# One-hots built by one 128x1024 comparison with row numbers in PSUM, and gram products in one PSUM bank

### Which function is being tuned?

```python
e = jnp.stack([tbl_0[ids[:, 0]], ..., tbl_25[ids[:, 25]]], axis=1)      # 2048 x 26 x 128
combined = jnp.concatenate([e, r_dense_x[:, None, :]], axis=1)
interact = jnp.einsum('bfd,bgd->bfg', combined, combined)
z = interact[:, _TRIU_I, _TRIU_J]                                       # 351 pairs a sample
h = jnp.concatenate([z, r_dense_x], axis=1)                             # 479
h = jnp.maximum(h @ W_top1 + b_top1, 0.0)                               # 512
h = jnp.maximum(h @ W_top2 + b_top2, 0.0)                               # 256
y = h @ W_top3
```

### What was edited?

Row numbers move from SBUF to PSUM. The four comparisons of a ring place, each of one index row with a row number given as a per-partition scalar, become one instruction with two tensor operands: the indices of two tables (int16, in SBUF, read twice) and the row numbers (float32, in PSUM, each read 512 times in a row). PSUM has no room for that beside the two gram banks, so one of those goes, and a gram group waits until the group before it has been copied out.

```diff
-        row_no = sb("row_no", [P, KT])
...
-        gram_ps = [ps(f"gram_ps{b}", [P, BANK]) for b in range(2)]
+        gram_ps = ps("gram_ps", [P, BANK])
+
+        row_no = ps("row_no", [P, KT])
...
-                pe.wait_ge(gram_evac[n % 2], GRS // 2 * i + n // 2 + 1)
-                out = gram_ps[n % 2][:, 0:GRAM_Q * FIELDS].rearrange("p (k f) -> p k f", k=GRAM_Q)
+                pe.wait_ge(gram_evac, GRS * i + n + 1)
+                out = gram_ps[:, 0:GRAM_Q * FIELDS].rearrange("p (k f) -> p k f", k=GRAM_Q)
...
-                for k, t in product(range(KD), range(2)):
-                    made = nc.vector.tensor_scalar(onehot[:, step % RING, k, t, :], ids_bc[:, 2 * p + t, :],
-                                                   row_no[:, d * KD + k:d * KD + k + 1], None, ALU.is_equal)
-                made.then_inc(onehot_made, 1)
+                nc.vector.tensor_tensor(
+                    onehot[:, step % RING].rearrange("p k t n -> p k (t n)"),
+                    ids_bc[:, 2 * p:2 * p + 2, :].rearrange("p t n -> p (t n)").unsqueeze(1).to_broadcast(
+                        [P, KD, 2 * NCOL]),
+                    row_no[:, d * KD:(d + 1) * KD].unsqueeze(2).to_broadcast([P, KD, 2 * NCOL]),
+                    ALU.is_equal).then_inc(onehot_made, 1)
...
-                    for b in range(2):
-                        dve.wait_ge(gram_evac[b], GRS // 2 * i + (s + 1) * GR // 2 + 1)
+                    dve.wait_ge(gram_evac, GRS * i + (s + 1) * GR + 1)
...
-            for b in range(2):
-                nc.vector.memset(gram_ps[b][:], 0.0).then_inc(pads_ready, 1)
+            nc.vector.memset(gram_ps[:], 0.0).then_inc(pads_ready, 1)
...
-                     gram_ps[n % 2][:, 0:GRAM_Q * FIELDS].rearrange("p (k f) -> p k f", k=GRAM_Q)).then_inc(
-                         gram_evac[n % 2], 1)
+                     gram_ps[:, 0:GRAM_Q * FIELDS].rearrange("p (k f) -> p k f", k=GRAM_Q)).then_inc(gram_evac, 1)
```

More of the change, by code:

```diff
@@ L151, in dlrm_tower @@
         gram_ready = sem("gram_ready")
-        gram_evac = [sem(f"gram_evac{b}") for b in range(2)]
+        gram_evac = sem("gram_evac")
         tower_ready = sem("tower_ready")
@@ L233, in dlrm_tower @@
         USES = AT_3 + 1
-        assert USES % 2 == 0 and GRS % 2 == 0
+        assert USES % 2 == 0
         w1_sizes = [size for _, size, _ in PAIR_STEPS] + [D]
@@ L478, in take_round @@
                             stages[stage](i + chunk, *at)
-            pe.wait_ge(pads_ready, 5)
+            pe.wait_ge(pads_ready, 4)
             take_round(0, [0, 1], first=True, steps=FIRST)
@@ L688, in _ @@
                 act.dma_start(b2_sb[:], b2.rearrange("(c p) -> p c", p=P)).then_inc(weights_loaded, 16)
-            for b in range(2):
+            for _ in range(2):
                 act.sem_inc(tr_evac)
-                act.sem_inc(gram_evac[b])
+            act.sem_inc(gram_evac)
             take_round(0, [0, 1], first=True, steps=FIRST)
```

### What did one profiled run look like?

The page is one execution under the profiler, slowest core; times in us unless marked ns, Lnnn a source line. Parts: engine busy times, 40 slices in busy tenths (PEclk is TensorE's granted clock), DMA queues, the critical chain, the costliest instruction groups (busy, mean ns, idle before and its releaser), DMA issues. The chain is left out here.

```text
span 384.8 us, 14666 instructions
## 1 busy us (share of the span) xinstructions
PE 334.2 (87%) x6320; PEld 314.8 (82%) x6320; DVE 289.5 (75%) x1157; ACT 149.8 (39%) x257; POOL 264.0 (69%) x263
## 2 busy tenths in 40 slices
PE   0297747989998999899998989899998999899777
PEld 0276646888998999799998989899998999899666
DVE  5499973999479966899479947897589957981441
ACT  2256125252433435243524434443426243344422
POOL 5777777777877787777777787778777777760000
PEclk9999886999999999999999999999999999999989
DMA  4956444242124322233224322333224322220000
GB/s 116 341 181 178 124 123 127 53 99 66 49 58 80 82 66 57 71 92 85 52 70 94 71 53 57 79 85 64 53 71 99 80 56 56 66 55 5 3 0 3
DMA packets 25440, 31.00 MB, mean 81 GB/s; under 512 B 7744, under 2 KB 19520, under 8 KB 25376
## 3 DMA queue, kind: packets, MB, share of 16 engines
q0 software_dynamic: 8192, 16.79, 16.9%
q1 hardware_dynamic: 14224, 11.10, 11.3%
q10 hardware_dynamic: 2960, 2.17, 2.1%
HBM read 30.03 MB, written 0.01 MB: 78 GB/s over the span
## 5 line engine op out<-in xcount | busy, mean ns | idle before, releaser
L334 POOL DMA_INDIRECT rows<-in_tbl,idx x256 | 263.3, 1028 | 79.9 <-issue 76.8
L522 DVE TENSOR_SCALAR onehot<-ids_bc,row_no 128x256 fp32r<-128x256 int16 x640 | 195.5, 378 | 15.0 <-PE tr_ps L360 12.3
L360 PE MATMUL tr_ps<-onehot,table_hi 128*128 128x256 f32 x640 | 163.2, 294 | 24.9 <-DVE table_lo L491 19.0
L360 PE MATMUL tr_ps<-onehot,table_lo 128*128 128x256 f32 x640 | 156.7, 284 | 0.0
L360 PEld LDWEIGHTS tr_ps<-onehot,table_hi 128*128 128x128 f32 x640 | 123.3, 193 | 28.9 <-issue 19.4
L360 PEld LDWEIGHTS tr_ps<-onehot,table_lo 128*128 128x128 f32 x640 | 123.5, 193 | 0.0
L596 ACT ACTIVATE vecs<-tr_ps 128x512 f32<-128x512 f32 (+1 forms) x80 | 68.9, 876 | 82.0 <-PE tr_ps L360 71.9
L596 ACT ACTIVATE work<-gram_ps 128x208 f32<-128x208 f32 x64 | 34.6, 541 | 85.9 <-PE gram_ps L385 81.5
L385 PE MATMUL gram_ps<-vecs 128*26 128x26 f32 x4096 | 53.9, 192 | 8.5 <-issue 6.0
L385 PEld LDWEIGHTS gram_ps<-vecs 128*26 128x26 f32 x4096 | 44.5, 104 | 20.1 <-issue 6.9
L537 DVE STREAM_TRANSPOSE work<-work 128x32 f32<-128x32 f32 x416 | 52.6, 192 | 10.6 <-issue 5.4
(11 more groups left out here) (55 smaller groups left out, 247.3 us busy)
## 6 DMA issues: line engine op xcount, KB each, us to landing
work<-in_lookup_tbl SPq DMA_DIRECT2D x8, 512.0 KB, 5.5
rows<-in_tbl,idx POOLq DMA_INDIRECT x256
ids_bc<-in_lookup_ids SPq DMA_DIRECT2D x7, 384.0 KB
ids_bc<-in_lookup_ids SPq DMA_DIRECT2D x7, 256.0 KB
dense_next<-in_x_cols SPq DMA_DIRECT2D x8, 128.0 KB
raw_w<-in_lookup_tbl SPq DMA_DIRECT2D x2, 512.0 KB, 9.6
raw_w<-in_w_rows ACTq DMA_DIRECT2D x3, 256.0 KB, 4.8
ids_bc<-in_lookup_ids ACTq DMA_DIRECT2D x2, 256.0 KB
```

The source lines that it names most:

```text
L334: pool.indirect_dma_start(out=rows[s][:, f, :], out_offset=None, in_=tables[IN_SLOT[f]][:, :], in_offset=bass.IndirectOffsetOnAxis(ap=idx[ ...
L360: last = nc.tensor.matmul(tr_ps[n % 2][:, t, 0:NCOL], part[:, 2 * p + t, d * KD + k, :], onehot[:, step % RING, k, t, :], start=first_k an ...
L522: made = nc.vector.tensor_scalar(onehot[:, step % RING, k, t, :], ids_bc[:, 2 * p + t, :], row_no[:, d * KD + k:d * KD + k + 1], None, ALU ...
```

### How long did it take before?

| | before |
|---|---|
| median of three runs | 385.65 us |
| the profiled execution: its own time, its span | 386.55 us, 384.8 us |
| TensorE matmuls busy | 334.2 us (87%) |
| VectorE busy | 289.5 us (75%), 1157 instructions |
| of that the 640 one-hot comparisons | 195.5 us |
| ScalarE busy | 149.8 us (39%) |
| GpSimd busy | 264.0 us (69%) |
| 20 to 95 us: TensorE, VectorE busy; granted clock | 59.22, 66.58 of 75 us; 0.91 |
| 135 to 175 us: TensorE, VectorE busy; granted clock | 38.36, 31.94 of 40 us; 1.00 |
| 295 to 335 us: TensorE, VectorE busy; granted clock | 38.43, 32.56 of 40 us; 1.00 |
| 350 to 385 us: TensorE, VectorE busy; granted clock | 26.96, 11.26 of 35 us; 0.95 |

### What happened to the run time?

Change in run time: -0.59%.

| | before | after |
|---|---|---|
| median, six runs each | 385.55 us | 383.36 us |
| range of the runs | 384.79 to 385.74 us | 381.99 to 383.93 us |
| ratio after to before | | 0.9941, 95% interval 0.9922 to 0.9960 |
| the profiled execution: its own time, its span | 386.55, 384.8 us | 382.67, 380.9 us |
| VectorE instructions | 1157 | 676 |

The kernel became 2.3 us faster (385.55 us times 0.0059). So single times of the traces are read here for where something happened, and the size comes from the timed runs.

A forecast was written before the change was run, and what follows sets the result against it. The prediction took TensorE to bound the middle and VectorE the fill. Gains of 1.5 and 1.2 us less costs of 0.9 and 0.4 us gave 1.4 us faster, 384.2 us, range 382.2 to 386.4.

The forecast's parts named there:

- Middle rounds bound by TensorE, the fill by VectorE: Middle: TensorE busy 38.4 of every 40 us, VectorE 32; fill: VectorE works without a gap from 20 to 54 us.
- The new instruction takes as long as a table split of the same size, about 1.15 us, PSUM or not: VectorE's new comparison: mean 1.235 us and pitch about 1.15 us, as for a table split, whether or not PSUM is read.
- A gain of about 0.1 us a place: VectorE, each ring place: about 0.1 us saved, 16 us over 160 places, nearly all off the path.
- 1.5 us in the fill: Fill: some 15 ring places precede the last table split, for which TensorE waits 2.41 us; worth 1.5 us.
- 1.2 us in six middle rounds, because TensorE waits for VectorE once a round, 0.2 us each: Middle rounds: one TensorE wait for VectorE each, 0.21 to about 0.3 us; 1.2 us gained over six at 0.2 each.
- 0.9 us for the waits of the single bank in the fill with the stall behind them, 0.4 us in the drain: Fill: two waits of 0.6 us before a 4.08 us stall, charged 0.9 us with lost gain; drain: 0.4 us.
- this way out: Fill: if the 4.08 us stall is a fetch with its own end, it hides the bank waits and part of the gain.
- Sum: Whole kernel: 1.5 + 1.2 - 0.9 - 0.4 = 1.4 us faster, 384.2 us.
- the charge: Fill and drain: cost put down for the single gram bank, 0.9 us and 0.4 us.
- the two gains: Fill and middle rounds: time saved by shorter ring places, 1.5 us and 1.2 us.

### Why was the prediction right, and where its reasons were not?

The kernel became 2.3 us faster, ratio 0.9941 (0.9922 to 0.9960). The main cause: VectorE makes a ring place in 1.13 us and not in 1.25 us, because the new comparison has one operand in SBUF and one in PSUM and so stays clear of GpSimd's gathers. What shows it: with the gathers of all chunks but the first left out, the old form took 4.28 us for four places, less than the new form's 4.60 us; six middle rounds then took 243.6 us with the old form and 244.1 us with the new one, and the two kernels 374.40 and 374.26 us. And with the row numbers back in SBUF, so that both operands come from there, the kernel took 440.23 us.

- *Middle rounds bound by TensorE, the fill by VectorE.* Right. With the new comparison in the first list of steps the first gram copy-out starts at 48.7 to 49.2 us, without it at 51.8 to 52.2 us.
- *The new instruction takes as long as a table split of the same size, about 1.15 us, PSUM or not.* Right for the instruction: 1.13 us a place, 1214 ns in the mean with PSUM and 1220 ns with SBUF. But "PSUM or not" was read for VectorE alone. For the kernel the place decides between 383.4 and 440.2 us, because two SBUF operands stretch a gather of 0.94 us to as much as 5.70 us. The prediction looked at GpSimd nowhere. That it came out all the same was luck: the change had put the operand where no harm comes of it.
- *A gain of about 0.1 us a place.* The size was right (0.12 us; by the starts 0.11 us, as 16 old comparisons take 4.94 us from start to start and the 5.01 us of the prediction hold the end of the last), and no reason beyond a comparison of durations was given. The reason that offers itself, three instruction starts fewer, is wrong: without gathers the old form has a pitch of 0.26 us (4.20 us from start to start by 16), or 1.05 us a place; with them it has 0.31 us (4.94 us by 16). The new form has 1.13 us a place either way.
- *1.5 us in the fill.* The table split that TensorE waits for was started 2.05 us earlier in the trace, of which 0.38 us is an earlier start of the second table's split (14.72 for 15.10 us) that the change has no part in; 1.7 us is left. A further 1.0 us, which the prediction didn't have, came by the clock: in three traces with the old form in the fill the granted clock was 0.79 to 0.80 from 42 to 50 us, in three with the new form 1.00. Some of it was given back in the waits that follow, where the granted clock was 0.59 and not 0.80. In the timed runs the fill's share is smaller and poorly known: 0.4 us with the new comparison in the first list alone (ratio 0.9989, 0.9960 to 1.0018), 1.1 us as the difference between the whole change and the new comparison in the later places alone.
- *1.2 us in six middle rounds, because TensorE waits for VectorE once a round, 0.2 us each.* The size was right: with the new comparison in the later places alone the kernel was 1.1 us faster, ratio 0.9971 (0.9954 to 0.9988). In the traces the six rounds take 251.1 to 252.3 us with the old form and 250.0 to 251.0 us with the new one. The reason isn't shown, and the match may be luck: the trace of before has a wait for that VectorE result (`hid_lo`) only twice in the whole kernel, 0.4 us together, and not once in each round. Smaller ones could lie under the modelled ends of the matmuls.
- *0.9 us for the waits of the single bank in the fill with the stall behind them, 0.4 us in the drain.* This is the mis-sized term. The waits came (0.86 and 0.94 us), and the stall of 4.08 us shrank to 1.80 us by more than both. With the bank alone the whole kernel had a ratio of 1.0002 (0.9974 to 1.0031): 0.1 us slower, and at most 1.2 us, where 1.3 us were charged. The prediction had named this way out, that the stall hides the waits, and taken it for the lesser part. For the drain alone the runs decide nothing: from the 57th gram copy-out to the end the trace of before takes 36.5 us and five with one bank 36.6 to 37.7 us, at different granted clocks.
- *Sum.* 1.4 us were forecast. Without the charge it would have been 2.7 us, with 2.3 us measured. The forecast was near, but its terms weren't: the cost didn't come, the two gains together were up to 0.4 us too large, and the first of them has a share of the clock that nobody had foreseen.

What stays open: what the stall waits for, which the profile doesn't show, and how the shorter places help the middle rounds in detail. The stall also varies: over all the kernels measured it lasted 4.08, 3.29 and 1.81 us in three traces with two banks, and 1.02 to 2.28 us in seven with one bank, where with the two waits ahead of it it comes to 2.5 to 3.8 us. In the middle rounds the 0.4 us of waits for VectorE are gone after the change; where the rest was gained no row shows. A comparison with PSUM row numbers beside two gram banks wasn't tried: no bank is left for it. Row numbers in the unused part of a gram bank weren't tried either.

### What carries over to other kernels?

Before giving VectorE a second tensor operand, look at what GpSimd does at that time: gathers that no one waits for can become the bound, as they did here with both operands in SBUF (440.2 for 383.4 us). A small operand that is read again and again can be a candidate for PSUM, even if a bank must be taken from a buffer pair whose waits fall where another wait ends later anyway. And a duration taken from a trace is that of an instruction among its neighbours: ask which neighbour made it so before putting it down to the instruction's own cost.

### What did the runs show of the hardware?

The old comparison, with one SBUF tensor and one scalar per partition, hinders GpSimd too, and is hindered by it. In the kernel before, GpSimd and VectorE at one place:

```profile
260.98 0.94 POOL L334 DMA_INDIRECT rows<-in_tbl,idx  x1 [0.30 <-issue]
262.22 4.70 POOL L334 DMA_INDIRECT rows<-in_tbl,idx  x1 [0.30 <-issue]
267.23 0.94 POOL L334 DMA_INDIRECT rows<-in_tbl,idx  x1 [0.31 <-issue]
```

```profile
261.83 4.28 DVE L522 TENSOR_SCALAR onehot<-ids_bc,row_no 128x256 fp32r<-128x256 int16 x16
266.03 0.88 DVE L554 SCALAR_TENSOR_TENSOR hid_lo<-tower_ps,hid_hi 128x256 fp32r<-128x256 f32 x2
```

One gather is held for 4.70 us and ends behind the run of comparisons, and those run at the pace that they have with GpSimd idle, 4.28 us for 16. This happened four times in the trace of before (at 94, 136, 220 and 262 us); in other runs of 16 both went on, the gathers mostly at 0.94 us and the comparisons at 4.82 to 5.12 us. With the row numbers in PSUM no gather took over 1.73 us in the first trace (1.92 us in the second), and those over 1.4 us lie in the fill, where the table and weight splits read two SBUF operands.

The Trainium skill, in "SBUF — State Buffer", section "Who interferes with whom", counts `tensor_scalar` among the operations that can take the port pair that VectorE shares with GpSimd. This trace agrees with 4.70 us for one gather. It also shows a gather waiting through several VectorE instructions that follow each other closely: 16 of the old comparisons here, and with both operands in SBUF four of the new ones (5.70 us).

The gathers, with the transfers that they start, cost TensorE time as well, in both forms: six rounds took 251.9 us with them and 243.6 us without in the old form, 251.0 and 244.1 us in the new one, though TensorE never waited for rows. No run here tells by what way.
